# The norm's products of the six-layer stage on VectorE in place of ScalarE, with new tables of places

### Which function is being tuned?

```python
def _ln(x, eps=1e-05):
    m = jnp.mean(x, axis=-1, keepdims=True)
    v = jnp.var(x, axis=-1, keepdims=True)
    return (x - m) * jax.lax.rsqrt(v + eps)
def _adaln(x, emb, w, b):
    gb = emb[:, 0, :] @ w.T + b
    g, be = jnp.split(gb, 2, axis=-1)
    return _ln(x) * (1.0 + g[:, None, :]) + be[:, None, :]
# per layer, for both batches (h is the normed x):
# h = adaln1(x); x += softmax(rope(h Wq) rope(h Wk)^T / sqrt(8) + mask) (h Wv) Wo
# h = adaln2(x); x += softmax(rope(h Cq) rope(ctx Ck)^T / sqrt(8) + mask) (ctx Cv) Co
# h = adaln3(x); x += gelu(h F1 + b1) F2 + b2
```

### Which lines change?

The function `apply` and its three calls move from ScalarE to VectorE, and there each product is one `tensor_scalar` with the mean and the root as columns; the small step that made `lnu` and raised the semaphore `seeded` goes away. All tables of places are new, and so is `WINDOW`. The tables are cut here to the rows in which a unit's length and its norms can be read; the places of the score tiles, exponentials and sums are all new too.

```diff
-WINDOW = 1128
+WINDOW = 1177
...
 TENSOR (even unit)
-     "NORM1": [269], "NORM2": [1686], "NORM3": [2324]
+     "NORM1": [251], "NORM2": [1715], "NORM3": [2404]
 TENSOR (odd unit)
-     "NORM1": [64], "NORM2": [1514], "NORM3": [2112]
+     "NORM1": [71], "NORM2": [1517], "NORM3": [2201]
...
 VECTOR (even unit)
-     "STATS1": [208], "STATS2": [1621], "STATS3": [2263], "FEED_BACK": [2456]
+     "STATS1": [191], "STATS2": [1645], "STATS3": [2350], "FEED_BACK": [2536]
+     "APPLY1": [238], "APPLY2": [1697], "APPLY3": [2391]
 VECTOR (odd unit)
-     "STATS1": [0], "STATS2": [1453], "STATS3": [2046], "FEED_BACK": [2242]
+     "STATS1": [0], "STATS2": [1427], "STATS3": [2122], "FEED_BACK": [2340]
+     "APPLY1": [53], "APPLY2": [1469], "APPLY3": [2188]
...
 SCALAR (even unit)
-     "APPLY1": [255], "APPLY2": [1670], "APPLY3": [2310]
 SCALAR (odd unit)
-     "APPLY1": [48], "APPLY2": [1500], "APPLY3": [2098]
...
 ScalarE
-                def apply(n, count):
-                    act.wait_ge(seeded, count)
-                    for t in range(TB):
-                        k = n % B * TB + t
-                        ins = act.activation(m.xn[:, k, :], m.y[:, k, :], ACT.Identity, bias=m.lnu[:, t:t + 1],
-                                             scale=m.rs[:, t:t + 1])
-                    ins.then_inc(xn_ready, 1)
...
 VectorE
                 def seed():
                     rstd_steps(c_, dve, m, TB, False)
-                    dve.scalar_tensor_tensor(m.lnu[:, 0:TB], m.mv[:, 0:TB, 0], -1.0, m.rs[:, 0:TB], ALU.mult, ALU.mult)\
-                        .then_inc(seeded, 1)
+
+                def apply(n, count):
+                    for t in range(TB):
+                        k = n % B * TB + t
+                        ins = dve.tensor_scalar(m.xn[:, k, :], m.y[:, k, :], m.mv[:, t, 0:1], m.rs[:, t:t + 1],
+                                                ALU.subtract, ALU.mult)
+                        if t < TB - 1:
+                            c_.step(ins)
+                    ins.then_inc(xn_ready, 1)
```

More of the change, by code:

```diff
@@ L1330 @@
 GROUPS = TILES // 2
-WINDOW = 1128
+WINDOW = 1177
 TENSOR = (
[4 rows of a table removed]
-     "TURN_MAX": [698, 887, 1116, 1357],
[4 rows of a table removed]
[L1344 to L1359, removed]
[8 rows of a table removed]
-     "TURN_MAX": [402, 599, 835, 1073],
[4 rows of a table removed]
[L1373 to L1392, removed]
[4 rows of a table added]
+     "TURN_MAX": [678, 871, 1074, 1295],
[4 rows of a table added]
+     "WEIGH": [802, 859, 908, 960, 995, 1035, 1165, 1198, 1235, 1322, 1335, 1384, 1449, 1484, 1520, 1553],
+     "TURN_BACK": [980, 1218, 1415, 1572],
+     "CONTEXT": [1601],
+     "OUT": [1618],
+     "NORM2": [1715],
+     "CQ": [1733, 1747],
+     "MAX_X": [1781, 1818, 1841, 1857, 1874, 1898, 1915, 1945],
+     "TURN_MAX_X": [1984],
+     "ST_X": [2000, 2028, 2071, 2100, 2123, 2164, 2205, 2230],
+     "WEIGH_X": [2057, 2136, 2193, 2263],
+     "TURN_BACK_X": [2086, 2177, 2241, 2283],
+     "CONTEXT_X": [2310],
+     "OUT_X": [2330],
+     "NORM3": [2404],
+     "FEED": [2425, 2436, 2455, 2466],
+     "FEED_BACK": [2499],
[8 rows of a table added]
+     "TURN_MAX": [411, 626, 837, 1010],
[4 rows of a table added]
+     "WEIGH": [495, 526, 583, 613, 707, 755, 793, 840, 973, 1041, 1073, 1121, 1164, 1196, 1236, 1268],
+     "TURN_BACK": [634, 865, 1142, 1298],
+     "CONTEXT": [1315],
+     "OUT": [1357],
+     "NORM2": [1517],
+     "CQ": [1539, 1548],
+     "MAX_X": [1581, 1597, 1613, 1639, 1665, 1688, 1705, 1721],
+     "TURN_MAX_X": [1757],
+     "ST_X": [1770, 1792, 1824, 1859, 1899, 1928, 1951, 1992],
+     "WEIGH_X": [1838, 1887, 1964, 2021],
+     "TURN_BACK_X": [1872, 1914, 2008, 2055],
+     "CONTEXT_X": [2073],
+     "OUT_X": [2096],
+     "NORM3": [2201],
+     "FEED": [2226, 2239, 2259, 2270],
+     "FEED_BACK": [2303],
+     "NORM1": [71],
+     "Q": [124, 135],
+     "K": [101, 110],
+     "V": [89]},
@@ L1393 @@
 )
 VECTOR = (
-    {"MAX": [460, 477, 493, 510, 526, 543, 559, 576, 590, 598, 606, 620, 628, 641, 649, 663, 675, 683, 704,
[3 rows of a table removed]
[L1399 to L1437, removed]
+    {"MAX": [463, 471, 489, 498, 516, 532, 549, 565, 579, 587, 595, 611, 619, 642, 650, 664, 676, 684, 698,
[3 rows of a table added]
+     "SPLIT_MAX": [672, 862, 1058, 1288],
+     "NORMALISE": [998, 1248, 1431, 1593],
+     "OUT": [1631],
+     "STATS2": [1645],
+     "SEED2": [1666],
+     "ROTATE_X": [1745, 1759],
+     "ADD_X": [1772],
+     "MAX_X": [1805, 1835, 1851, 1868, 1884, 1909, 1926, 1958],
+     "SPLIT_MAX_X": [1975],
+     "NORMALISE_X": [2096, 2187, 2250, 2292],
+     "OUT_X": [2341],
+     "STATS3": [2350],
+     "SEED3": [2365],
+     "FEED_BACK": [2536],
+     "STATS1": [191],
+     "SEED1": [212],
+     "ROTATE_Q": [335, 344],
+     "ADD_Q": [352],
+     "ROTATE_K": [308, 326],
+     "REST_Q": [369],
+     "LAST_Q": [390],
+     "APPLY1": [238],
+     "APPLY2": [1697],
+     "APPLY3": [2391]},
@@ new lines @@
+    {"MAX": [261, 269, 277, 287, 295, 303, 311, 322, 330, 338, 347, 358, 366, 374, 382, 391, 399, 410, 423,
+             431, 439, 447, 461, 482, 514, 532, 540, 550, 558, 575, 589, 603, 611, 622, 638, 651, 668, 684,
+             701, 717, 726, 742, 759, 767, 775, 791, 805, 813, 821, 832, 840, 854, 868, 881, 889, 897, 910,
+             926, 934, 942, 950, 962, 974, 988],
+     "SPLIT_MAX": [406, 618, 828, 996],
+     "NORMALISE": [645, 875, 1152, 1308],
+     "OUT": [1382],
+     "STATS2": [1427],
+     "SEED2": [1443],
+     "ROTATE_X": [1552, 1559],
+     "ADD_X": [1573],
+     "MAX_X": [1591, 1607, 1630, 1656, 1682, 1699, 1715, 1732],
+     "SPLIT_MAX_X": [1748],
+     "NORMALISE_X": [1881, 1924, 2017, 2066],
+     "OUT_X": [2108],
+     "STATS3": [2122],
+     "SEED3": [2143],
+     "FEED_BACK": [2340],
@@ L1438 @@
      "STATS1": [0],
      "SEED1": [22],
[L1440 to L1444, removed]
+     "ROTATE_Q": [135, 146],
+     "ADD_Q": [154],
+     "ROTATE_K": [115, 122],
+     "REST_Q": [180],
+     "LAST_Q": [199],
+     "APPLY1": [53],
+     "APPLY2": [1469],
+     "APPLY3": [2188]},
 )
 SCALAR = (
-    {"EXP": [762, 770, 790, 802, 822, 829, 847, 855, 862, 869, 891, 903, 911, 918, 928, 935, 942, 950, 964,
[3 rows of a table removed]
[L1451 to L1469, removed]
@@ L1470 @@
-    {"EXP": [465, 472, 483, 490, 498, 505, 515, 522, 529, 536, 555, 562, 576, 611, 618, 625, 657, 670, 677,
[3 rows of a table removed]
[L1474 to L1492, removed]
+    {"EXP": [750, 757, 779, 786, 806, 819, 843, 850, 863, 883, 893, 900, 912, 936, 943, 950, 958, 965, 978,
[3 rows of a table added]
+     "COPY_MAX": [684, 877, 1081, 1301],
+     "COPY_SUMS": [972, 1211, 1406, 1565],
+     "CONTEXT": [1610],
+     "NORM2": [1724],
+     "COPY_MAX_X": [1992],
+     "EXP_X": [2014, 2042, 2085, 2114, 2140, 2178, 2221, 2248],
+     "COPY_SUMS_X": [2069, 2160, 2209, 2275],
+     "CONTEXT_X": [2323],
+     "NORM3": [2415],
+     "GELU": [2436, 2457, 2470, 2478],
+     "NORM1": [260],
+     "PART_Q": [361],
+     "V": [291],
+     "PART_K": [348],
+     "PART_Q2": [377],
+     "PART_K2": [368]},
@@ new lines @@
+    {"EXP": [463, 470, 477, 484, 491, 499, 510, 517, 524, 531, 541, 556, 563, 573, 586, 600, 677, 684, 693,
[3 rows of a table added]
+     "COPY_MAX": [417, 632, 851, 1021],
+     "COPY_SUMS": [626, 857, 1134, 1288],
+     "CONTEXT": [1325],
+     "NORM2": [1530],
+     "COPY_MAX_X": [1762],
+     "EXP_X": [1783, 1816, 1838, 1872, 1913, 1942, 1969, 2006],
+     "COPY_SUMS_X": [1852, 1900, 1988, 2034],
+     "CONTEXT_X": [2083],
+     "NORM3": [2210],
+     "GELU": [2238, 2263, 2272, 2282],
+     "NORM1": [80],
+     "PART_Q": [173],
+     "V": [101],
+     "PART_K": [144],
+     "PART_Q2": [192],
+     "PART_K2": [167]},
@@ L1493 @@
 )
 GPSIMD = (
[L1495 to L1498, removed]
-     "LAST_K": [363]},
-    {"VX": [1514],
-     "BIAS": [2112],
-     "ADD_K": [113],
-     "REST_K": [133],
-     "LAST_K": [154]},
+    {"VX": [1710],
+     "BIAS": [2404],
+     "ADD_K": [334],
+     "REST_K": [355],
+     "LAST_K": [375]},
+    {"VX": [1481],
+     "BIAS": [2201],
+     "ADD_K": [130],
+     "REST_K": [151],
+     "LAST_K": [174]},
 )
 SYNC = (
-    {"STACK_MAX": [711, 905, 1130, 1370],
-     "PART_Q": [394],
-     "PART_K": [336],
-     "PART_Q2": [412],
-     "LAST_Q": [424],
-     "PART_K2": [363],
-     "LAST_K": [376]},
@@ L1514 @@
-    {"STACK_MAX": [418, 612, 856, 1092],
-     "PART_Q": [166],
-     "PART_K": [133],
-     "PART_Q2": [190],
-     "LAST_Q": [202],
-     "PART_K2": [154],
-     "LAST_K": [184]},
+    {"STACK_MAX": [691, 884, 1088, 1308],
+     "PART_Q": [373],
+     "PART_K": [355],
+     "PART_Q2": [391],
+     "LAST_Q": [403],
+     "PART_K2": [409],
+     "LAST_K": [421]},
+    {"STACK_MAX": [424, 639, 858, 1028],
+     "PART_Q": [186],
+     "PART_K": [151],
+     "PART_Q2": [204],
+     "LAST_Q": [216],
+     "PART_K2": [174],
+     "LAST_K": [222]},
@@ L2059, in copy_norm @@
```

(23 more changed lines are left out.)

### Where does the old version spend its time?

One profiled execution on the slowest core, in us unless ns is written; L12 is line 12 of the kernel. 1 busy time (PEld: TensorE's weight loads), 2 busy tenths in 40 slices (PEclk: granted clock), 3 DMA queues, 4 the chain that ended last, 5 costly groups with the idle time before them and its releaser, 6 DMA issues. The chain is left out here.

```text
span 2974.8 us, 32357 instructions
## 1 busy us (share of the span) xinstructions
PE 2500.1 (84%) x11288; PEld 961.9 (32%) x11288; DVE 1675.9 (56%) x3709; ACT 1174.3 (39%) x1984; POOL 143.1 (5%) x143
## 2 busy tenths in 40 slices
PE   5999798689995947898897989889798898965699
PEld 2333233433333721322223223222322322222244
DVE  4666656346665676835664573566557447522644
ACT  2333232022222313652664555266455536532121
POOL 0000000011110030000000000000000000001000
PEclk9999888699997975975898797589779859775799
DMA  3000000200000020000100010010001000002000
GB/s 127 1 1 1 1 1 1 99 1 1 1 1 1 1 73 11 22 1 22 37 1 22 1 37 1 21 38 1 22 1 37 8 15 22 1 1 89 0 1 7
DMA packets 38098, 54.35 MB, mean 18 GB/s; under 512 B 5137, under 2 KB 34610, under 8 KB 36402
## 3 DMA queue, kind: packets, MB, share of 16 engines
q1 hardware_dynamic: 37938, 52.28, 5.7%
HBM read 32.34 MB, written 0.52 MB: 11 GB/s over the span
## 5 line engine op out<-in xcount | busy, mean ns | idle before, releaser
L2175 DVE TENSOR_REDUCE C_nm<-ps 128x1 f32<-128x512 f32 x768 | 506.9, 685 | 306.9 <-PE ps L1675 302.6
L2034 ACT ACTIVATE C_prob<-ps 128x512 f32<-128x512 f32 x768 | 429.7, 594 | 218.4 <-PE ps L1695 211.9
L1675 PE MATMUL ps<-C_ks,C_qs 62*128 62x512 bf16 x768 | 302.9, 460 | 61.7 <-DVE C_nm L2175 37.2
L1695 PE MATMUL ps<-C_qs,C_ks 64*128 64x512 bf16 x768 | 276.6, 425 | 36.4 <-ACT C_prob L2034 33.4
L1710 PE MATMUL ps<-C_prob,C_va 128*32 128x512 f32 x1536 | 229.5, 673 | 7.5 <-ACT C_prob L2034 7.5
L2127 ACT ACTIVATE C_u<-ps,C_biasx 77x512 f32<-77x512 f32 x192 | 120.8, 678 | 173.6 <-PE ps L1818 173.6
L1814 PE MATMUL ps<-C_qx,C_kc 32*77 32x512 f32 x384 | 163.9, 941 | 11.0 <-ACT C_u L2127 9.5
L1675 PEld LDWEIGHTS ps<-C_ks,C_qs 62*128 62x128 bf16 x768 | 63.8, 97 | 294.6 <-DVE C_nm L2175 150.6
L1695 PEld LDWEIGHTS ps<-C_qs,C_ks 64*128 64x128 bf16 x768 | 60.7, 94 | 298.1 <-ACT C_prob L2034 194.1
L714 DVE TENSOR_REDUCE A_nm<-ps 128x2 f32<-128x1024 f32 x64 | 77.5, 1211 | 112.5 <-PE ps L497 112.4
L1791 PE MATMUL ps<-C_kc,C_qx 32*128 32x308 f32 x384 | 102.8, 616 | 19.7 <-DVE C_qx L2261 9.8
(11 more groups left out here) (366 smaller groups left out, 4018.3 us busy)
## 6 DMA issues: line engine op xcount, KB each, us to landing
C_ks<-C_parts SPq DMA_DIRECT2D x72, 128.0 KB, 2.4
C_qs<-C_parts SPq DMA_DIRECT2D x72, 128.0 KB, 2.4
C_w<-in_C_w SPq DMA_DIRECT2D x6, 1090.0 KB, 7.5
D_w<-in_D_ew SPq DMA_DIRECT2D x8, 768.0 KB, 11.1
B_w<-in_B_ew SPq DMA_DIRECT2D x8, 514.0 KB, 10.5
normw_later<-in_norm_w SPq DMA_DIRECT2D x1, 2304.0 KB
A_w<-in_A_w SPq DMA_DIRECT2D x2, 1024.0 KB, 12.3
A_w<-in_A_w SPq DMA_DIRECT2D x2, 768.0 KB, 8.8
```

What stands on the lines that cost most here:

```text
L1675: pe.matmul(ps[:, S_BANK + hp, :], lhsT=qs[side(hp, MAX_ROW), b, 2 * q + pq, t * P:(t + 1) * P], rhs=ks[side(hp, MAX_ROW), b, 2 * q + pq, ...
L1695: pe.matmul(ps[:, ST_BANK + hp, :], lhsT=ks[side(hp, HALF), b, 2 * q + pq, kt * P:(kt + 1) * P], rhs=qs[side(hp, HALF), b, 2 * q + pq, :], ...
L2034: act.activation(prob[:, kt % 2, pq, hp, :], ps[:, ST_BANK + hp, :], ACT.Exp, scale=SCALE)\
L2175: dve.tensor_reduce(nm[:, q % 2, t, pq, hp:hp + 1], ps[:, S_BANK + hp, :], AX.X, ALU.max, negate=True).then_inc(max_done, 1)
```

### How long did it take before?

| What | Value |
|---|---|
| Median of 3 runs | 2980.62 us (2976.61 to 3037.73) |
| Profiled execution, its own time | 2976.61 us |
| Profiled execution, its span | 2974.8 us |
| TensorE busy | 2500.1 us, 84% |
| VectorE busy | 1675.9 us, 56% |
| ScalarE busy | 1174.3 us, 39% |
| GpSimd busy | 143.1 us, 5% |
| Mean granted TensorE clock | 0.84 |

### What was expected?

TensorE, busy 1395.67 of 1626 us in the six-layer stage, was taken as nearest to the limit. The terms gave 2980.6 - 14 + 5 + 30 = 3002 us; 3000 us was predicted, range 2950 to 3055 us.

### What happened to the run time?

Slower: a run takes 1.5% more time than it did.

The changed kernel took 3015.67 us (median of 12 runs, 2998.60 to 3054.45), the kernel before, run beside it, 2993.98 us (median of 12, 2946.05 to 3046.97). The ratio is 1.0148, with a 95% interval of 1.0093 to 1.0202: the change makes the kernel slower. Every ratio here leaves out the runs of a kernel that lie over 1.5% above its own fastest, which are 7 of the 12 before and 1 of the 12 changed, so it puts the loss higher than the medians do, which lie 0.7% apart side by side and 0.4% apart if the median of all 52 runs of the kernel before, 3005.0 us, is taken. The loss is thus 0.4 to 1.5%. The profiled executions differ by 1.1%: 3010.00 us with a span of 3008.2 us, against 2976.61 and 2974.8 us.

A forecast was written before the change was run, and what follows sets the result against it.

The forecast's parts named there:

- the norm's chain gets 0.8 us shorter: Six-layer stage's 36 norms: products on VectorE shorten each chain about 0.8 us, winning 14 us of at most 28.
- VectorE can carry 49 us more: VectorE: the norm products add 49 us, mostly filling idle time while row maxima wait for TensorE; 5 us charged.
- the new tables cost 30 us of the 73 us: Tables of places: 646 places more mean 73 us if followed; unforced gaps close up, so 30 us charged.
- The way to the other side: Tables of places: places mean only order, the longer window costs nothing, the shorter norm chain remains; about 2960 us.

### Why was the prediction right or wrong?

**What set the outcome.** The new order of places costs the time, and the moved products do not. With only the products moved, under the old places, the kernel took 0.9958 of the time before (0.9888 to 1.0028); with only the new places, and the products on ScalarE, 1.0205 (1.0098 to 1.0312); both together 1.0148 (1.0093 to 1.0202). TensorE's idle time in the six-layer stage says the same, and it counts none of the time by which matmuls get longer at a lower clock: 231.3 us before, 232.4 us with the products moved alone, 256.3 us in the changed kernel, 271.6 us with the new places alone. The last figure may overstate the places, since the norms of that kernel also took longer (45.4 us for the six of a layer instead of 38.7).

**The forecast.** 3000 us was forecast, 19 us or 0.7% above the 2980.62 us before, in a range of 2950 to 3055 us; 3015.67 us was measured. The side and the range were right. How good the size was depends on the measure: the medians of the two kernels side by side lie 21.7 us apart, while the ratio of 1.0148 is worth 44 us.

**Step: the norm's chain gets 0.8 us shorter, which gives back 14 us of TensorE's waits.** The first half held and the second did not. A product took 341 ns on VectorE as against 482 ns on ScalarE, and under the old places each norm became 0.83 us shorter (33.7 us for the six of a layer). TensorE's wait for normed tiles fell there from 88.9 to 73.3 us over the stage, but its wait for row maxima rose from 37.2 to 48.4 us, and all its idle time together stayed where it was (232.4 against 231.3 us). The ratio of that kernel is worth 12 us, which is not told apart from none. In the changed kernel the norms took 38.6 us a layer, no less than before; the new places put row maxima between the root steps and the products. Shortening them there, by putting the products directly behind the root steps, took them to 35.8 us and gave 1.0229: in this kernel the norm chain is not what the period hangs on.

**Step: VectorE can carry 49 us more, for a charge of 5 us.** It held in the main. VectorE's busy time in the stage rose by 32.0 us and not by 49, from 887.58 to 919.56: the 144 products of 341 ns follow each other so closely that they cover 40.0 us together, and the small steps that went away had covered 5.8 us. With just that load and the old places the kernel was not slower. Idle time to fill was there: in the stretch of 1080 us read ahead of the forecast, row maxima waited 220 us for TensorE. The 11.2 us more that TensorE waited for row maxima may be the charge; it about cancels the gain of the step above, where the forecast had 9 us left.

**Step: the new tables cost 30 us of the 73 us that their places would give, since gaps that nothing forces close up.** The direction was right, and the runs can't tell the size from 30 us. Between the products moved alone and the changed kernel, TensorE's idle time in the stage rose by 23.9 us, the medians lie 31.0 us apart (2984.65 and 3015.67 us), the two ratios 57 us, and the stages of the two profiled executions 51.9 us, of which the first was among the quicker of its kernel. So the gaps closed up in part. What did not close came back as TensorE's waits: against the kernel before, those for row maxima, for exponentials and for the stacked parts of q and k rose by 7.6, 10.8 and 11.4 us. The 30 us was a charge set between nothing and 73 us and not worked out from the order of any engine, so that it fits is in part luck.

**The way to the other side: places are only an order, so a longer window costs nothing and 2960 us results.** The premise is true and the conclusion is wrong. Places are only an order, but each engine follows it strictly, so the order is what decides. With nothing changed but the window, 1128 to 1170, the kernel took 1.1221 of the time (1.1084 to 1.1359): TensorE idled 225.6 us in four layers where it had idled 128.1. The forecast had no such case in it. A new table is as good as the whole mix it makes, and neither its window nor the length of one chain says that.

**The clock, which the forecast left out.** In the two profiled executions half of the loss in the four middle layers is clock: TensorE idles 20.6 us more and is busy 21.0 us more with the same matmuls, at 0.78 against 0.81. Over many runs this half does not show as a cost of the change. A straight line through all runs of each kernel with a recorded clock (without the one of 4526.28 us), time over mean granted clock:

```
kernel                          runs  mean time  mean clock  time on the line at 0.830
before                            40     3012.1      0.8279     3006.2 us
changed                           12     3018.3      0.8300     3018.3 us
products moved alone               9     2978.4      0.8399     3006.7 us
new places alone                   4     3054.5      0.8233     3030.5 us
```

Runs of the kernel before and of the changed one fall by about 28 us for each 0.01 of clock, and single runs of the kernel before lie anywhere from 2946 to 3120 us, so one execution of each can't measure the change. The mean clocks of these two differ by 0.002 only, and not against the change. At the same clock the changed kernel is 12 us behind the kernel before, the new places alone are 24 us behind (a line through four runs), and the products moved alone change nothing.

**Not settled.** Which pairs of steps in the new order cost it stays open, and so does whether the order itself lowers the clock. One suspect was tried by itself: with the odd unit's first score tiles placed later in the changed kernel, the wait for the stacked parts went back from 34.3 to 23.2 us, but the four middle layers stayed at 1071.9 us (1071.1 in the change), and the median came down only from 3015.67 to 3009.60 us; TensorE idled 12.8 us less and was busy 13.6 us more. The ratio of that kernel was 1.0034 (0.9993 to 1.0074), so more than the 6 us of the medians can't be excluded. The opposite edit under the old places, the tiles placed earlier, did cost time: ratio 1.0086 (1.0016 to 1.0156), with that wait at 34.5 us. The longer cross-attention parts (85 against 74 us in odd units, 75 against 65 in even ones) go with the loss, but squeezing their places gave 1.1212, so that they cause it is not shown.

### What carries over to other kernels?

When a change comes with a new order of work, run the old order with the new code and the new code's order with the old code; here the moved products were what was meant and cost nothing, and the order that came with them did. In kernels whose engines follow a fixed order, the order is a quantity of its own: read it from what TensorE waits for in each part of the period, and don't carry over a new table because its model says that it fits. And compare the granted clock along with the time, over many runs: a difference of 0.01 between two executions was worth about 28 us here, as much as the change itself, and less idle time on TensorE is no gain if the clock takes it back.

### What did the runs show of the hardware?

The same work takes two lengths, with the clock. These are two stretches of the second middle layer of the kernel before (start and end, length, busy us and instructions of PE, PEld, DVE, ACT and POOL, mean granted clock, DMA share, GB/s):

```profile
1733.20:1791.20 58.00, 51.88 (x311) 16.84 (x313) 46.39 (x105) 35.80 (x66) 0.29 (x1) 1.00 0.01 1
1791.20:1832.10 40.90, 40.76 (x135) 9.26 (x127) 9.30 (x20) 18.25 (x33) 0.00 (x0) 0.50 0.00 1
```

and these the stretches at the same distance from the layer's start in the next layer, in the same order of work:

```profile
1998.10:2056.10 58.00, 52.74 (x291) 15.86 (x287) 44.23 (x100) 33.13 (x61) 0.29 (x1) 0.87 0.00 1
2056.10:2097.00 40.90, 38.04 (x220) 12.07 (x217) 17.95 (x52) 30.88 (x56) 1.27 (x1) 1.00 0.01 2
```

In the one layer the clock fell from 1.00 to 0.50 (2.4 to 1.2 GHz) for 40.9 us, after 58 us at full clock in which TensorE was busy for 51.88 us, and it did 135 matmuls; in the other it kept the full clock and did 220. Those layers lasted 264.9 and 253.6 us. So a stretch like this at half clock goes with about 11 us more, and whether it comes differs between layers of one execution. The Trainium skill's page "TensorE: Matmul & The Clock Gate", Part 1, says that the array's clock is gated to one of two rates, 1.2 or 2.4 GHz, by how busy TensorE has been recently. The two rates agree with the rows, 0.50 and 1.00. The fall here came after a busy stretch in which TensorE never paused for more than 0.6 us, and the next layer, busy for 52.74 of its 58 us at a mean clock of 0.87, had no fall behind it. In this kernel TensorE's busy time alone does not tell when the clock falls.

The pause that odd units have at their first score tile did not tell it either: with 11 us of it taken away over the stage, the granted clock in the four middle layers was 0.78 as before that edit, and TensorE was busy for 13.6 us longer. Busy time of TensorE is therefore a poor measure of its work here: 901.39 us before, 922.44 us in the change, for the same matmuls. The Trainium skill's page "Perfetto Trace Analysis", section "Identifying the Most-Contended Engine", says that the busy share of matmuls is not a good measure of how close a kernel is to its roofline, and names among the measures to use instead the busy share of weight loads. The trace agrees in part: from the kernel before to the changed one, PEld rose by 0.9% (300.81 to 303.41 us) where PE rose by 2.3%, but with the window of 1170, at a clock of 0.67, the same 4256 loads took 345.32 us, so their time follows the clock too.
